# A two-layer decoder: the steps outside the cross attention's loop in another order on every engine

**Profiler page.** How to read it: one execution, slowest core, us unless ns; L and a number is a source line. 1 busy time by engine, 2 the same in 40 slices (tenths; PEclk the granted TensorE clock), 3 DMA queues, 4 the chain that set the end, 5 groups by cost and what they waited for, 6 DMA issues and landing times.

```text
span 947.1 us, 21267 instructions
## 1 busy us (share of the span) xinstructions
PE 890.9 (94%) x6504; PEld 464.3 (49%) x6504; DVE 782.3 (83%) x2090; ACT 633.4 (67%) x1787; POOL 663.4 (70%) x689
## 2 busy tenths in 40 slices
PE   4899998899999999999999999999889997999987
PEld 2354554444444545555545555555435555665443
DVE  6898888558867889999999999999968687888684
ACT  3798889744555666676676776666744488998550
POOL 5788888777775667667666666666656689674772
PEclk9899999799999999999999999999999998999999
DMA  9899999986555666656556556656565689986756
GB/s 357 192 174 167 179 174 175 202 186 116 96 90 134 118 124 128 122 115 131 117 123 126 114 120 132 118 117 124 132 119 129 145 148 171 156 158 108 147 128 145
DMA packets 384303, 136.32 MB, mean 144 GB/s; under 512 B 369760, under 2 KB 370400, under 8 KB 381792
## 3 DMA queue, kind: packets, MB, share of 16 engines
q1 hardware_dynamic: 384224, 135.39, 70.7%
HBM read 42.01 MB, written 2.10 MB: 47 GB/s over the span
## 4 chain that ended last, share of the span: by engine, by line
PE 74%; DVE 6%; POOL 5%; DMA 5%; ACT 4%; issue 3%; SPq 3%; ACTq 0%; DVEq 0%; POOLq 0%
PE bank L199 70%; ACT big L867 2%; PE bank L763 2%; DMA small<-small 2%; PE bank L223 1%; POOL big L705 1%; DMA big<-big 1%; PE bank L758 1%; POOL small L705 1%; SPq L658 1%; SPq L653 1%; DMA stage<-in_weights 1%; DMA hT<-cT_lo 1%; DVE st L1716 0%; DMA mv<-in_vectors 0%
## 5 line engine op out<-in xcount | busy, mean ns | idle before, releaser
L199 PE MATMUL bank<-w_hi,hT 128*128 128x512 f16 (+2 forms) x1024 | 313.7, 368 | 7.1 <-DMA hT<-cT_lo 2.4
L199 PE MATMUL bank<-w_lo,hT 128*128 128x512 bf16 (+2 forms) x512 | 187.3, 368 | 0.0
L199 PE MATMUL bank<-w_hi,small 128*128 128x512 f16 x512 | 162.8, 379 | 5.5 <-DVE small L1644 5.5
L1470 POOL TENSOR_TENSOR small<-small,mhalf 128x4 f32<-128x4 f32 x64 | 64.8, 1013 | 128.6 <-DVE small L1018 128.6
L199 PEld LDWEIGHTS bank<-w_hi,hT 128*128 128x128 f16 (+1 forms) x1024 | 100.2, 99 | 107.9 <-issue 9.2
L1571 ACT ACTIVATE small<-small 128x128 f32<-128x128 f32 x256 | 98.8, 390 | 0.6 <-DVE small L1632 0.6
L199 PE MATMUL bank<-w_lo,small 128*128 128x512 bf16 x256 | 97.0, 379 | 0.0
L1486 POOL TENSOR_TENSOR w_lo<-stage,w_hi 128x512 bf16<-128x512 f32 x64 | 84.2, 1316 | 0.4 <-ACT w_hi L1607 0.4
L867 ACT ACTIVATE big<-bank,small 128x128 f32<-128x128 f32 x256 | 72.6, 386 | 15.6 <-DVE small L973 14.8
L199 PEld LDWEIGHTS bank<-w_hi,small 128*128 128x128 f16 x512 | 50.1, 98 | 66.8 <-DVE small L1644 7.0
L199 PE MATMUL bank<-small,big 128*128 128x17 f16 (+2 forms) x960 | 77.6, 213 | 4.4 <-DMA big<-big 2.2
(11 more groups left out here) (209 smaller groups left out, 2156.0 us busy)
## 6 DMA issues: line engine op xcount, KB each, us to landing
stage<-in_weights SPq DMA_DIRECT2D x16, 1024.0 KB, 6.2
stage<-in_weights SPq DMA_DIRECT2D x64, 256.0 KB, 2.8
small<-in_ctxT SPq DMA_DIRECT2D x2, 1024.0 KB, 12.0
big<-big SPq DMA_TRANSPOSE x128, 3.3
small<-in_ctx SPq DMA_DIRECT2D x2, 1024.0 KB, 5.6
out<-x SPq DMA_DIRECT2D x8, 256.0 KB, 2.7
small<-small SPq DMA_TRANSPOSE x104, 3.2
x<-in_x SPq DMA_DIRECT2D x2, 512.0 KB, 6.8
```

The costliest lines, as they stand in the source:

```text
L199: last = nc.tensor.matmul(out, lhs(a, c), rhs(b, c), start=start and n == 0, stop=stop and n == 3 * chunks - 1)
L1470: nc.gpsimd.tensor_tensor(rq, ve, chip.mhalf[:, 0:4], ALU.pow).then_inc(root.sem, 1)
```

**Starting point.**

- median of 3 runs: 953.03 us (952.94 to 956.21)
- the profiled execution's own time: 948.86 us
- its span: 947.1 us
- TensorE (PE) busy: 890.9 us, 94%
- VectorE (DVE) busy: 782.3 us, 83%
- GpSimd (POOL) busy: 663.4 us, 70%
- ScalarE (ACT) busy: 633.4 us, 67%
- the chain that ended last: PE 74%, DVE 6%, POOL 5%, DMA 5%, ACT 4%, issue 3%, SyncE's queue 3%

**Reference program.**

```python
x = x + _L0_attn_ref(_layernorm(x), ...)                    # 32 heads of 16, clip, q/k layer norm, ALiBi, causal
x = x + _L0_xattn_ref(_layernorm(x), ctx_4096, mask, ...)   # 32 heads of 128, 8 key/value heads, rms norm of q and k
x = x + _L0_ffn_ref(_layernorm(x), ...)                     # dense base + 8 gated low-rank experts
x = x + _L1_attn_ref(_layernorm(x), ...)                    # 32 query heads, 8 key/value heads of 16
x = x + _L1_xattn_ref(_layernorm(x), ctx_4096, ...)         # one head of 512
x = x + _L1_ffn_ref(_layernorm(x), ...)                     # product with a sign matrix, scaled
```

**Change tried.** The five order texts get another order on all engines. The steps are the same ones, with the same instructions and the same semaphores; so are buffers, loads and the loop of the cross attention. The comment on the change is that the order was "laid out with the places of the instruction fetches known". The diff, cut to TensorE's part of three texts and to the loads:

```diff
 SELF_ORDER = [{
     "tensor": """
-        +v_1 p_turn_7 +scores_2 +scores_3 +v_2 +v_3 +++q_0 pv_4 pv_5 +++q_1 +++q_2 pv_6 pv_7 +scores_4 +scores_5
-        +++k_0 +++q_3 +++k_1 +++k_2 +scores_6 +scores_7 +++k_3 +pv_0 +pv_1 out_0 out_1 out_2 out_3 ++scores_0 +pv_2
-        ++scores_1 ++v_0 +pv_3
+        p_turn_7 +scores_2 +++q_0 +scores_3 +++q_1 pv_4 +v_1 +++q_2 +++q_3 +++k_0 pv_5 pv_6 pv_7 +scores_4 +scores_5
+        +v_2 +v_3 +++k_1 +++k_2 +++k_3 +scores_6 +scores_7 out_0 +pv_0 +pv_1 out_1 out_2 out_3 ++scores_0 +pv_2 +pv_3
+        ++scores_1 ++v_0
...
 }, {
     "tensor": """
-        +scores_6 +scores_7 +p_turn_4 +++q_0 +pv_1 +++q_1 +++q_2 ++scores_0 ++scores_1 +p_turn_7 +pv_2 +pv_3 +++q_3
-        ++scores_2 out_0 ++scores_3 +pv_4 +pv_5 ++p_turn_1 +++k_0 +++k_1 +pv_6 +pv_7 +++k_2 +++k_3 ++scores_4 out_1
-        ++scores_5 out_2 out_3 ++pv_0
+        +scores_6 +scores_7 +p_turn_4 +++q_0 +++q_1 +++q_2 +++q_3 ++scores_0 ++scores_1 +pv_1 +pv_2 +pv_3 +pv_4
+        +p_turn_7 +++k_0 ++scores_2 ++scores_3 +++k_1 out_0 +pv_5 ++p_turn_1 +pv_6 +pv_7 +++k_2 +++k_3 ++scores_4
+        ++scores_5 out_1 out_2 out_3 ++pv_0
...
 FILL_ORDER = {
     "tensor": """
-        row_turn_0_0 q_0_0 row_turn_0_1 q_1_0 q_2_0 q_3_0 k_0_0 k_1_0 k_2_0 k_3_0 row_turn_0_2 q_0_1 q_1_1 k_0_1 k_1_1
-        k_2_1 k_3_1 q_2_1 q_3_1 row_turn_0_3 v_0_0 scores_0_0 scores_1_0 v_1_0 scores_2_0 v_2_0 scores_3_0 v_3_0 k_0_2
...
+        row_turn_0_0 row_turn_0_1 q_0_0 q_1_0 q_2_0 q_3_0 k_0_0 k_1_0 k_2_0 k_3_0 row_turn_0_2 k_0_1 k_1_1 q_0_1 q_1_1
+        q_2_1 q_3_1 k_2_1 k_3_1 scores_0_0 scores_1_0 row_turn_0_3 scores_2_0 v_0_0 v_1_0 v_2_0 scores_3_0 row_turn_0_4
...
     "sync": """
-        x_load_0_0 ident_load_0_0 mat_load_0_0 mat_load_0_1 x_load_0_1 ctx_load_0_0 rows_load_0_0 table_load_0_0
-        mat_load_0_2 x_load_0_2 ctx_load_0_1 mat_load_0_3 q_turn_0_0 k_turn_0_0 k_turn_1_0 q_turn_1_0 key_load_0_0
...
+        ident_load_0_0 x_load_0_0 x_load_0_1 mat_load_0_0 mat_load_0_1 x_load_0_2 rows_load_0_0 table_load_0_0
+        ctx_load_0_0 mat_load_0_2 mat_load_0_3 k_turn_0_0 q_turn_0_0 q_turn_1_0 ctx_load_0_1 k_turn_1_0 key_load_0_0
...
 BRIDGE_ORDER = {
     "tensor": """
-        p_turn_7_5 scores_2_6 scores_3_6 pv_4_5 pv_5_5 pv_6_5 pv_7_5 scores_4_6 v_1_6 scores_5_6 v_2_6 scores_6_6
-        v_3_6 scores_7_6 out_0_5 out_1_5 out_2_5 pv_0_6 pv_1_6 scores_0_7 out_3_5 scores_1_7 scores_2_7 p_turn_7_6
...
+        p_turn_7_5 v_1_6 scores_2_6 scores_3_6 pv_4_5 pv_5_5 pv_6_5 pv_7_5 v_2_6 v_3_6 scores_4_6 scores_5_6 pv_0_6
+        pv_1_6 scores_6_6 pv_2_6 scores_7_6 p_turn_7_6 scores_0_7 out_0_5 out_1_5 scores_1_7 scores_2_7 pv_3_6 out_2_5
...
```

More of the change, by code:

```diff
@@ new lines @@
+        k_stat_0_0 prep_0_2 row_lo_0_1 k_norm_0_0 prep_0_3 q_norm_0_0 row_z_0_3 row_stats_0_5 row_stats_0_6 row_lo_0_2
+        row_stats_0_7 mat_lo_0_2 mat_lo_2_2 q_clip_0_1 k_clip_0_1 max_0_0 max_1_0 k_stat_0_1 q_stat_0_1 max_2_0
+        row_z_0_4 row_lo_0_3 q_norm_0_1 p_hi_1_0 max_3_0 max_4_0 k_norm_0_1 q_clip_0_2 max_5_0 v_clip_0_0 q_stat_0_2
+        max_6_0 row_lo_0_4 p_hi_5_0 row_z_0_5 max_7_0 k_clip_0_2 q_norm_0_2 k_stat_0_2 row_lo_0_5 o_take_0_0 row_z_0_6
+        mat_lo_0_3 max_0_1 mat_lo_2_3 max_1_1 p_lo_7_0 k_norm_0_2 p_hi_1_1 max_2_1 max_3_1 o_take_1_0 q_clip_0_3
@@ new lines @@
+        mat_hi_0_3 ctx_hi_0_1 ctx_hi_0_2 exp_0_0 ctx_hi_0_3 row_hi_0_3 mat_hi_1_3 exp_1_0 p_hi_0_0 exp_2_0 ctx_hi_0_4
+        p_hi_2_0 q_hi_0_1 q_hi_1_1 row_hi_0_4 exp_3_0 p_hi_3_0 exp_4_0 exp_5_0 k_hi_0_1 p_hi_4_0 v_hi_0_0 v_hi_1_0
+        k_hi_1_1 exp_6_0 exp_7_0 p_hi_6_0 row_hi_0_5 q_hi_0_2 ctx_hi_0_5 mat_hi_2_3 mat_hi_3_3 p_hi_7_0 ctx_hi_0_6
+        exp_0_1 p_hi_0_1 exp_1_1 ctx_hi_0_7 o_hi_0_0 k_hi_0_2 exp_2_1 exp_3_1 o_hi_1_0 row_hi_0_6 p_hi_2_1 v_hi_0_1
+        p_hi_3_1 weight_hi_0_0 weight_hi_0_1 exp_4_1 exp_5_1 k_hi_1_2 row_hi_0_7 q_hi_1_2 p_hi_4_1 exp_6_1 exp_7_1
@@ new lines @@
+        p_turn_0_0 p_turn_1_0 p_turn_2_0 p_turn_3_0 q_turn_0_1 q_turn_1_1 k_turn_0_1 p_turn_4_0 p_turn_5_0 k_turn_1_1
+        p_turn_6_0 key_load_0_1 p_turn_0_1 q_turn_0_2 p_turn_1_1 o_turn_0_0 k_turn_0_2 p_turn_2_1 p_turn_3_1 q_turn_1_2
+        p_turn_4_1 p_turn_5_1 k_turn_1_2 p_turn_6_1 q_turn_0_3 p_turn_0_2 p_turn_1_2 o_turn_0_1 k_turn_0_3 p_turn_2_2
+        p_turn_3_2 p_turn_5_2 p_turn_4_2 p_turn_6_2 q_turn_1_3 k_turn_1_3 p_turn_0_3 q_turn_0_4 p_turn_1_3 o_turn_0_2
+        k_turn_0_4 p_turn_2_3 p_turn_3_3 p_turn_4_3 k_turn_1_4 p_turn_5_3 q_turn_1_4 p_turn_6_3 p_turn_0_4 p_turn_1_4
@@ L358 @@
+        p_turn_2_4 o_turn_0_3 q_turn_0_5 k_turn_0_5 p_turn_3_4 q_turn_1_5 p_turn_4_4 p_turn_5_4 k_turn_1_5 p_turn_6_4
+        q_turn_0_6 p_turn_0_5 p_turn_1_5 p_turn_2_5 o_turn_0_4 p_turn_3_5 k_turn_0_6 k_turn_1_6 p_turn_4_5 p_turn_5_5
+        p_turn_6_5 q_turn_1_6 q_turn_0_7 p_turn_0_6 p_turn_1_6 p_turn_2_6 o_turn_0_5
     """,
@@ new lines @@
+        out_3_5 pv_4_6 scores_3_7 v_0_7 pv_5_6 v_1_7 v_2_7 v_3_7 scores_4_7 pv_6_6 pv_7_6 scores_5_7 scores_6_7
+        scores_7_7 pv_0_7 pv_1_7 pv_2_7 p_turn_7_7 pv_3_7 key_0_0 key_1_0 value_0_0 key_0_1 key_1_1 pv_4_7 pv_5_7
+        pv_6_7 out_0_6 out_1_6 out_2_6 out_3_6 pv_7_7 key_0_2 key_1_2 slot_q_0_0 out_0_7 out_1_7 out_2_7 key_0_3
+        key_1_3 out_3_7 key_0_4 key_1_4 value_1_0 value_0_1 key_0_5 key_1_5 key_0_6 key_1_6 value_0_2 key_0_7 key_1_7
+        value_0_3 value_1_1 slot_q_0_1 value_1_2 value_0_4 value_1_3 slot_q_0_2 value_1_4 value_0_5 value_1_5 value_0_6
@@ new lines @@
+        x_add_0_5 key_row_0_0 max_2_7 p_hi_1_7 max_3_7 norm_z_0_1 o_take_0_6 v_clip_0_7 max_4_7 max_5_7 o_take_1_6
+        max_6_7 value_weight_lo_0_0 max_7_7 value_weight_lo_2_0 p_hi_5_7 norm_stats_0_2 p_lo_7_7 key_stats_0_0
+        key_scale_0_0 key_stats_1_0 key_scale_1_0 o_take_0_7 value_weight_lo_0_1 norm_z_0_2 norm_stats_0_3
+        key_stats_0_1 key_stats_1_1 key_scale_0_1 o_take_1_7 x_add_0_6 key_scale_1_1 key_stats_0_2 key_stats_1_2
+        key_scale_0_2 key_scale_1_2 key_stats_0_3 key_stats_1_3 value_lo_0_0 value_weight_lo_2_1 key_scale_0_3
@@ new lines @@
+        key_stats_0_4 x_add_0_7 key_stats_1_4 norm_z_0_3 key_scale_1_3 norm_stats_0_4 slot_q_0_0 key_scale_0_4
+        key_scale_1_4 key_stats_0_5 key_stats_1_5 value_lo_0_1 key_scale_0_5 key_stats_0_6 key_scale_1_5 norm_z_0_4
+        slot_q_split_0_0 norm_stats_0_5 key_stats_1_6 value_lo_0_2 key_stats_0_7 key_scale_0_6 norm_z_0_5 value_lo_1_0
+        key_scale_1_6 norm_stats_0_6 key_stats_1_7 value_lo_0_3 value_lo_1_1 value_lo_1_2 slot_q_0_1 norm_z_0_6
+        norm_stats_0_7 key_scale_0_7 value_lo_1_3 key_scale_1_7 value_lo_0_4 value_lo_1_4 value_lo_0_5 slot_q_split_0_1
@@ new lines @@
+        k_hi_1_7 exp_6_6 exp_7_6 p_hi_4_6 norm_hi_0_0 exp_0_7 value_weight_hi_0_0 value_weight_hi_1_0 p_hi_6_6 p_hi_7_6
+        exp_1_7 value_weight_hi_2_0 value_weight_hi_3_0 p_hi_0_7 exp_2_7 exp_3_7 v_hi_0_7 p_hi_2_7 exp_4_7 p_hi_3_7
+        exp_5_7 exp_6_7 p_hi_4_7 exp_7_7 v_hi_1_7 p_hi_6_7 p_hi_7_7 o_hi_0_6 query_weight_hi_0_0 query_weight_hi_1_0
+        norm_hi_0_1 key_take_0_0 key_take_1_0 o_hi_1_6 value_weight_hi_0_1 value_weight_hi_1_1 key_take_0_1 o_hi_0_7
+        key_hi_0_0 key_hi_1_0 key_take_1_1 query_weight_hi_2_0 value_weight_hi_2_1 query_weight_hi_3_0 key_hi_0_1
@@ new lines @@
+        o_hi_1_7 value_weight_hi_3_1 key_take_0_2 key_take_1_2 norm_hi_0_2 key_hi_1_1 key_hi_0_2 key_take_0_3
+        key_take_1_3 key_hi_1_2 value_hi_0_0 key_hi_0_3 key_take_0_4 slot_q_0_0 key_take_1_4 key_hi_1_3 key_hi_0_4
+        norm_hi_0_3 key_take_0_5 key_hi_1_4 key_take_1_5 query_weight_hi_0_1 query_weight_hi_1_1 key_take_0_6
+        value_hi_0_1 slot_q_split_0_0 key_take_1_6 value_hi_1_0 norm_hi_0_4 key_hi_0_5 value_hi_0_2 key_hi_1_5
+        query_weight_hi_2_1 key_take_0_7 key_hi_0_6 key_hi_1_6 key_take_1_7 value_hi_0_3 value_hi_1_1 norm_hi_0_5
@@ new lines @@
+        value_hi_1_2 slot_weights_0_0 slot_q_0_1 norm_hi_0_6 value_hi_1_3 slot_weights_0_1 value_hi_0_4 key_hi_0_7
+        key_hi_1_7 slot_q_split_0_1 slot_q_0_2 value_hi_1_4 value_hi_0_5 slot_weights_0_2 value_hi_1_5 value_hi_0_6
+        query_weight_hi_3_1 norm_hi_0_7 slot_q_split_0_2 slot_q_0_3 slot_scores_0_0 slot_weights_0_3 slot_p_split_0_0
+        value_hi_0_7 value_hi_1_6 slot_q_split_0_3 slot_scores_0_1 slot_q_0_4 value_hi_1_7 slot_p_split_0_1
+        slot_q_split_0_4 slot_scores_0_2 slot_q_0_5
@@ new lines @@
+        p_lo_4_6 norm_lo_0_0 p_lo_5_6 weight_lo_0_6 value_weight_lo_1_0 norm_root_0_1 p_lo_6_6 p_lo_0_7 weight_lo_0_7
+        p_lo_1_7 p_lo_2_7 v_lo_0_7 p_lo_3_7 value_weight_lo_3_0 p_lo_4_7 p_lo_5_7 p_lo_6_7 o_lo_0_6 norm_root_0_2
+        v_lo_1_7 query_weight_lo_0_0 query_weight_lo_1_0 key_root_0_0 norm_lo_0_1 o_lo_1_6 key_root_1_0 o_lo_0_7
+        key_lo_0_0 key_root_0_1 value_weight_lo_1_1 key_lo_1_0 key_root_1_1 o_lo_1_7 query_weight_lo_2_0
+        query_weight_lo_3_0 value_weight_lo_3_1 key_root_0_2 norm_root_0_3 key_lo_0_1 key_root_1_2 key_lo_1_1
@@ new lines @@
```

(50 more changed lines are left out.)

316 lines of the change are left out of this document (105 added, 211 removed).

**Estimate beforehand.** TensorE, busy 890.9 of 947.1 us, was taken as the bound, so only its 56 us of waits and the clock's cost could move. Some 6 us of waits plus 1 us from clock and loop waits: 953 - 7 = 946 us, range 934 to 958.

**After the run.** Change in run time: +0.53%.

The kernel became slower: 958.64 us (median of 10 runs, 952.40 to 962.44) against 953.90 us (10 runs, 950.89 to 956.21). The ratio is 1.0053, with a 95% interval of 1.0035 to 1.0071, or 3.3 to 6.8 us more. The two profiled executions took 959.67 and 948.86 us; they lie further apart than the medians because the one of before was the fastest of its kernel. Single executions spread by several us, so a stage is judged by several kernels where they are at hand, not by this pair alone.

What follows compares the result with a forecast made beforehand.

Steps and rivals of the forecast that it cites:

- The loops are worth nothing while TensorE is fed: First self-attention loop, 100 to 150 us: TensorE is busy all 50.00 us, so another order there gains nothing.
- The slower way that was named: Both loops: late score products delay exponentials and transposes, 1 us in each of four passes, 1 to 2 in a drain; chance 0.21.
- The 7.5 us wait for the first normed rows stays: Longest single TensorE wait, at the first turn: 7.5 us that the new order would leave in place.
- A quarter of the 23 us of movable idle time, some 6 us, will be saved: Straight-line stretches: of 30.9 us TensorE idle time some 23 are movable, and about a quarter, some 6 us, goes.
- most drains are chains that no order shortens: Drains: most are chains through ScalarE, GpSimd and the transposing transfers, which no order shortens; no size given.
- A denser order gets clock back: Two straight-line stretches at a granted clock of 0.86: denser work regains some, within 1 us for clock and loop waits.
- The idle time of the last drain (4.48 us from 900 to 925) can be lowered: 900 to 925 us: TensorE's 4.48 us idle counted among the straight-line waits that the new order could move.
- The second layer's score products wait 6.4 us for exponentials, and part of that can be covered: Second layer's self-attention: waits sum to 6.4 us; grouped query products ahead of the scores may cover a part.
- The wait of 1.48 us without a releaser fits a stalled fetch of instructions: Drain behind the first loop: a 1.48 us wait, read as a stalled fetch, that other ready work could hide.

**Why the prediction was wrong.**

The prediction was 946 us, range 934 to 958; it came to 958.64, slower instead of faster.

**The cause.** The new order lengthened two stretches by more than it gained in others: the one from the end of the first self-attention's loop into the cross attention, and the experts'.

*Behind the first self-attention's loop.* From the last sum into x inside that loop to the 21st sum of the cross attention into x, a point inside an unchanged loop, two traces with the old order take 283.7 and 285.8 us, and three with the order of the change 290.4 to 291.8. That is some 6 us more, and 4.7 of it is idle TensorE (9.2 and 10.6 us against 14.1 to 15.2). The first part of this stretch is the drain, up to the cross attention's first product of keys or values:

| order of loop and drain, trace | drain, us | TensorE idle in it | its granted clock | last sum of the loop to the 21st sum |
|---|---|---|---|---|
| old, old: the kernel before | 37.07 | 7.28 | 0.85 | 283.71 |
| old, old: only the second half's text new | 39.06 | 8.68 | 0.81 | 285.82 |
| new, new: the change | 42.75 | 12.21 | 0.76 | 291.83 |
| new, new: a turn of the experts' shares later | 40.08 | 11.53 | 0.82 | 290.69 |
| new, new: two weight splits later | 39.82 | 11.07 | 0.82 | 290.43 |
| new, old: the old drain text put back | 41.60 | 10.95 | 0.80 | 289.22 |
| old, new: the new drain text alone | 45.26 | 12.82 | 0.70 | 295.01 |

Of the 5.7 us by which the drain differs between the profiled executions of the two kernels, some 2.8 are left as the mean of the traces; the rest of the 6 us lies behind the drain, where the keys and values are made (246.6 and 246.8 us against 249.1 to 250.6). The idle time is longer in every trace of the new order. The lower clock of the change's trace is not in the two others with the same order.

A drain text suits the loop text ahead of it, or doesn't: with the new drain text alone in the kernel before, the whole kernel took 966.63 us, far more than with both new. With the old drain text put back behind the new loop it took 955.15 us, some 2.4 us of the 5.0 less by the ratios (1.0028 against 1.0053), but their intervals overlap, and the drain itself stayed at 41.6 us. TensorE's own places aren't the reason: moving the turn that waited 3.46 us made that wait vanish and another of 5.28 us appear (956.08 us), and moving three kinds of waiting steps left 957.75 us.

*The experts' stretch.* The new text of the second half (the cross attention's last turns, the experts, the first blocks of the second self-attention) alone in the kernel before made it 955.77 us, 2.6 us more (0.5 to 4.7 by the interval). That is the surest figure for this part. In the traces, from that 21st sum to the end, the new texts take 516.7 us on average (four kernels: the change, the two that move steps of TensorE in the drain, and the one with the old drain text; 515.3 to 518.2) against 514.05 (two kernels): 2.7 us more, though both traces of the old text are of executions 4 to 5 us under their kernels' medians, and part of the 2.7 may be that. Here two VectorE products of 0.29 us took 2.17 and 2.20 us, each to the end of a GpSimd subtraction of 128x1024 that the new order puts beside them, and TensorE's turn of the products waited 3.9 us; at the end of this wait the granted clock fell to the lower of its two levels, 0.51 from 736.3 to 739.8 us. With the new text alone one of the products was stretched in the same way (2.16 us). With GpSimd's subtractions put later, the products took 0.29 us each, but the subtractions then held up the first normed rows, and TensorE waited 5.6 us for those (960.04 us). With VectorE's work on these shares later instead, the same subtractions stretched two earlier steps of it, 0.18 us each otherwise, to 1.84 and 2.04 us. So that the subtractions stretch VectorE's work on the shares is shown; what share of the 2.6 us this makes isn't.

**What feeds the first drain late** is read from the traces and wasn't isolated by an edit. SyncE issues transposes in order. Its queue in the kernel before, and then after (start, length of the wait or issue):

```profile
159.14 1.29 SPq L663 DMA_TRANSPOSE big<-big  x1
...
162.10 1.25 SPq L653 DMA_TRANSPOSE big<-big  x1
```

```profile
158.81 1.23 SPq L663 DMA_TRANSPOSE big<-big  x1
...
162.57 1.25 SPq L653 DMA_TRANSPOSE big<-big  x1
```

Counted from the last sum of the loop (149.04 and 147.84), the transpose of attention output goes out at 10.1 us before and 11.0 after, behind a GpSimd split (its low half) that starts at 8.7 and 10.3. The key transpose behind it in the queue goes out at 13.1 and 14.7. The second trace of the old order has the same 10.1 and 13.1, and the two others of the new order have 11.0, and 14.8 and 14.3. The next two transposes of this line show no such difference: 23.1 and 25.2 us in the two traces of the old order, 24.0 to 25.5 in the three of the new. So these two transposes leave 0.9 to 1.8 us later in the new order; that this makes the idle time behind them isn't shown.

**The steps, one by one.**

- *The loops are worth nothing while TensorE is fed.* Right: it is busy for 50.00 of 50 us from 100 to 150 both times. The slower way that was named, score products delayed by grouped projections in both loops, was priced at 1 us a pass and 1 to 2 us in a drain, some 962 us. That the kernel came near that time is luck, as the passes aren't what cost it: three passes of the first loop took 55.9 us instead of 55.2 and three of the second 43.0 instead of 42.6, some 0.2 us a pass, and with the old loop text other kernels showed 55.3 and 56.4 us too. The drain and what follows it cost more than the 1 to 2 us.
- *The 7.5 us wait for the first normed rows stays.* Right, it didn't shrink: it is 8.7 us, and TensorE idles for 13.9 us of the first 25 instead of 14.05. The mark in the first loop comes 1.2 us sooner in the change and up to 3.8 us sooner in its variants, a small gain that the drain ate; part of it is the mark's new place in the loop's body.
- *A quarter of the 23 us of movable idle time, some 6 us, will be saved.* This step failed. In the sum, idle time was taken as something that a new order only lowers. In the fill and the two late drains it fell by some 1.8 us together in the profiled pair (14.05 to 13.90, 5.08 to 3.71, 4.48 to 4.23), but behind the first loop, from its last sum to the 21st sum of the cross attention, it rose by 4.7 us on average, 3.6 of them in the drain. TensorE's idle time of the whole span rose by 6.9 us in the profiled pair. That most drains are chains that no order shortens was said, but not that an order can lengthen them.
- *A denser order gets clock back.* None came back. In the profiled pair 0.86 became 0.76 from 150 to 200 us, the same part of the late drain went from 0.86 to 0.80, and TensorE's busy time over the span is 3.9 us higher for the same products. But the first drain's clock was 0.82 in two other traces of the new order and 0.81 in another of the old, and over whole executions the median granted clock is 0.977 for the change and 0.978 for the kernel before. So a loss of clock isn't shown either.
- *The idle time of the last drain (4.48 us from 900 to 925) can be lowered.* Right: from the second sum into x of the second layer's self-attention to the end, the change and three kernels that differ from it only in the drain behind the first loop take 129.0 to 129.6 us instead of 131.1. But from the 21st sum of the cross attention to that second sum the same four take 385.7 to 388.9 us instead of 383.2, so the back half comes out longer.
- *The second layer's score products wait 6.4 us for exponentials, and part of that can be covered.* Misread, and small: the instructions of that row run from 31.9 to 181.4 us only, so the waits are the first layer's, 3.7 us in the fill and 2.8 in the drain behind the first loop. They fell to 2.4 and 2.0. The waits of the first turns for normed rows fell from 11.7 to 9.2.
- *The wait of 1.48 us without a releaser fits a stalled fetch of instructions.* Not borne out. Such a wait of 1.52 us stands ahead of the first key product after the change; by the source that step waits until VectorE has taken the last turned probabilities, and in the trace it starts 0.1 us after VectorE is done with them; with a value product put ahead of it the wait vanished there. "Issue" in the records therefore also stands for a semaphore whose release wasn't matched. The instruction queues moved the same 34 and 45 packets before and after. What the 1.48 us of before were stays open.

**What stays open:** which engine's text makes the stretch behind the first loop longer (only whole texts and TensorE's part were tried), why it takes two parts of the order that suit each other, and how the loss of the back half divides between the experts and what follows. The traces of single executions differ by more than the medians (6 us and 2.7 us of the two stretches, against 4.7 us in all), so the shares of the two causes are estimates.

**What to carry to other kernels.**

Idle time at the end of a stage isn't a stock to draw a share from: find the chain that ends it, over all engines and the in-order queue of the transposes, and count a gain only for a step of that chain that comes sooner. Static orders of consecutive stages belong together; a text taken out of its pair can cost three times what the pair costs, so parts tested alone don't add up. Where VectorE's short instructions feed TensorE, look at what GpSimd does in the same moment before counting them at their usual length.

**Unexpected on the hardware.**

- A VectorE product of 128x128 in float32 takes 0.29 us, and 2.17 and 2.20 us when GpSimd's 128x1024 subtractions run beside it; it ends with them. Two products of 128x16 went from 0.18 to 1.84 and 2.04 us when a moved turn brought them beside the subtractions. It isn't only a matter of two inputs: a TENSOR_SCALAR of 128x512 went from 0.54 to 2.34 us beside the same subtraction. The Trainium skill, "GPSIMD Engine Reference", section "Key points", says that GpSimd shares its SBUF interfaces with VectorE and contends with instructions in a 2-port perf mode or with two SBUF inputs. The trace agrees for the products, which have two inputs (0.29 to 2.20 us); in which mode the TENSOR_SCALAR ran, the records don't show.
- The granted clock of a stretch isn't settled by the order alone. With the same order up to that point, the drain behind the first loop came out at a clock of 0.76 in one trace, where it took 42.75 us, and 0.82 in two others, where it took 40.08 and 39.82. TensorE's busy time in it was 30.54, 28.55 and 28.75 us.
- The time to the same mark in the first loop, with the same texts up to it, came out between 145.22 and 147.84 us in six profiled executions. A difference of 2 us in one stage of one pair of traces is not yet a difference.
